# Layer 0's second weight matrix multiplied in split parts, and the node-type products in row layout

## What was changed

1. Layer 0's W2: the first half of the rows for heads 2 to 5, and all rows for heads 6 and 7, go through the split path. The ELU output of such a head is itself split into `ehi` (ACT) and `elo` (DVE). ACT adds the bias to the aggregated sums of heads 0 to 6 (`z_out`, six activations a head); DVE did it before. The order of the `hi` and `lo` steps on ACT and DVE changes to fit. The last head's halves are taken by column half.
2. Layer 1's types: the node features become the stationary operand and the sum comes out by rows. Three of the four half-chunks of each of types 2 to 5 are split; the rest stays in fp32. The result is copied, transposed by PE and copied again. The one-hot matrices of the edges are made after the types.
3. In `out_W` and in the first product of both parts of layer 3 the lo·hi products of the first column half come last (`late`), and only they wait for the low part of the left side.
4. The second column half of the GAT outputs and of layer 3's last product is read by DVE directly from PSUM; in layer 2 the last W2 chunk pair is taken by column half.

```diff
+        for i in range(FIRST + 1, H0):
+            SPLIT += [(L0W1[i, a], h) for a in range(2) for h in range(2)]
+            if i - LAG >= W2FIRST:
+                SPLIT += [(L0W2[i - LAG, 0], h) for h in range(2)]
+        SPLIT += [(L0W2[H0 - 2, a], h) for a in range(2) for h in range(2)]
+        SPLIT += [(L0W2[H0 - 1, a], h) for h in range(2) for a in range(2)]
...
+        FT, TSLOTS = 2, 3
+        TYPED = [(t, a, h) for t in range(FT, TYPES - 1) for a, h in ((0, 0), (0, 1), (1, 0))]
+        TYPED += [(TYPES - 1, a, h) for a, h in ((0, 0), (1, 0), (0, 1))]
...
+                if late:
+                    for j in range(m):
+                        product(left_hi, hi_of(k), j, j == 0, False)
+                    for j in range(m):
+                        product(left_hi, lo_of(k), j, False, False)
+                    pe.wait_ge(ev(late[0]), late[1])
+                    for j in range(m):
+                        last = product(left_lo, hi_of(k), j, False, j == m - 1)
...
+            def w2_half(g, a, h, n):
+
+                pe.wait_ge(ev("elu_lo"), elu_parts(g, a))
+                split_half(AC[:, h, 0:HALF], n, h, False, g == H0 - 1 and a == 1, ehi, elo)
...
+            g = H0 - 1
+            for h in range(2):
+
+                for a in range(2):
+                    w2_half(g, a, h, L0W2[g, a])
+                if h == 0:
+                    edge_transposes(2)
+                    edge_transposes(3)
...
+            def turn_nodes(h):
+                pe.wait_ge(ev("nodes"), h + 1)
...
+                for k in range(3 * h, 3 * h + 3):
+                    last = pe.transpose(block_of(TP, k), tmp[:, 0, k * P:(k + 1) * P], ident[:, :])
+                last.then_inc(ev("nodes_T"), 1)
...
             for a in range(2):
                 pe.wait_ge(ev("hT"), a + 1)
                 dense(halves(HP), left_h, L1M[a], range(3 * a, 3 * a + 3), a == 0, a == 1)
+                if a == 0:
+                    turn_nodes(1)
...
+            def z_out(g):
+
+                act.wait_ge(ev("summed"), g + 1)
+                act.wait_ge(ev("elu"), g)
+                for k in range(KT):
+                    c = g * KT + k
+                    ins = act.activation(tmp[:, 0, k * P:(k + 1) * P], block_of(TP, k), ACT.Identity, bias=biasT[:, c:c + 1])
+                ins.then_inc(ev("z"), 1)
...
             for g in range(3, H0):
+                if g - LAG >= W2FIRST:
+                    lo_chunk(L0W2[g - LAG, 0])
                 if g < H0 - 1:
-                    lo_chunk(L0W1[g + 1, 0])
+                    lo(L0W1[g + 1, 0], 0)
                 dots(g)
                 if g < H0 - 1:
-                    lo_chunk(L0W1[g + 1, 1])
-                elu_in(g - 1)
+                    lo(L0W1[g + 1, 0], 1)
                 scores(g)
+                zmin(g - 1)
+                if g < H0 - 1:
+                    lo(L0W1[g + 1, 1], 0)
+                weights(g)
+                if g < H0 - 1:
+                    lo(L0W1[g + 1, 1], 1)
+                else:
+                    lo_chunk(L0W2[g - 1, 0])
                 elu_end(g - 1)
-                weights(g)
+                if g - 1 >= W2FIRST:
+                    elu_lo(g - 1, 0)
...
-            elu_in(H0 - 1)
-            elu_end(H0 - 1)
+            g = H0 - 1
+            elu_lo(g - 1, 1)
+            lo(L0W2[g - 1, 1], 0)
+
+            count["z"] = g
+            elu_in(g)
+            lo(L0W2[g - 1, 1], 1)
+            lo(L0W2[g, 0], 0)
+            elu_end(g)
+            lo(L0W2[g, 1], 0)
+            for a in range(2):
+                elu_lo(g, a)
+            for a in range(2):
+                lo(L0W2[g, a], 1)
```

More of the change, by code:

```diff
@@ L37 @@
 FIRST = 2
+W2FIRST = 2
 LAG = 2
@@ L164, in build @@
         xlo = parts[:, 4 * CHUNK + D:4 * CHUNK + 2 * D]
+        ehi = parts[:, 4 * CHUNK + 2 * D:4 * CHUNK + 3 * D]
+        elo = parts[:, 4 * CHUNK + 3 * D:4 * CHUNK + 4 * D]
         ohk = bias[:, 0:4, :].rearrange("p a b -> p (a b)").bitcast(BF16).rearrange("p (t n) -> p t n", t=ET)
@@ L199, in hidden_bank, with half_3 @@
             return (TP if n < 6 else SB)[:, n % 2, :]
+        def half_3(w, h):
+            return w[:, :, h * HALF:(h + 1) * HALF]
         def cols(buf):
@@ L211, in three, with typed_until, type_slot @@
             return ap.rearrange("p (k n) -> p k n", n=P)
+        FT, TSLOTS = 2, 3
+        TYPED = [(t, a, h) for t in range(FT, TYPES - 1) for a, h in ((0, 0), (0, 1), (1, 0))]
+        TYPED += [(TYPES - 1, a, h) for a, h in ((0, 0), (1, 0), (0, 1))]
+        def typed_until(engine, k):
+            t, a, h = TYPED[k]
+            if h == 0:
+                engine.wait_ge(ev("typed"), sum(1 for u in TYPED[:k + 1] if u[2] == 0))
+            else:
+                engine.wait_ge(used, L1T[t, a] + 1)
+        def type_slot(k, j):
+            c = (2 * (k % TSLOTS) + j) * 3 * HALF
+            return parts[:, c:c + 3 * HALF].rearrange("p (k c) -> p k c", k=3)
+        xm_hi, xm_lo = (parts[:, TSLOTS * CHUNK + j * D:TSLOTS * CHUNK + (j + 1) * D] for j in range(2))
         raw_landed = [sem(f"raw_landed{i}") for i in range(RAW)]
@@ L262, in build, with loads_of @@
         SPREAD = (1, 2, 3)
+        def loads_of(g):
+            return sum(1 for u in range(g % 3, g + 1, 3) if u not in SPREAD)
         def vrow(g):
@@ L302, in chunk_part, with elu_parts @@
         def chunk_part(n):
-            return 0 if n in [L1D["out_W", 0]] + [L0W1[i, 0] for i in range(H0)] + [L3W[y, r, 0] for y in (1, 2) for r in range(REL)] else 1
+            return 0 if n in [L1D["out_W", 0]] + [L0W2[i, 0] for i in range(H0)] + [L0W1[i, 0] for i in range(H0)] + [L3W[y, r, 0] for y in (1, 2) for r in range(REL)] else 1
+        def elu_parts(g, a):
+            if g < H0 - 2:
+                return g - W2FIRST + 1
+            return H0 - 2 - W2FIRST + 2 * (g - (H0 - 2)) + a + 1
         def first_halves(k):
@@ L459, in dense, with split_half, product @@
                 last.then_inc(used, 1)
-            def split_half(o, n, h, start, stop):
+            def split_half(o, n, h, start, stop, left_hi=xhi, left_lo=xlo, late=None):
                 k = SPLIT.index((n, h))
-                a = chunk_part(n)
+                a, m = chunk_part(n), shape_of(n)[0]
                 pe.wait_ge(ev("lo_made"), k + 1)
[L466 to L471, removed]
+                def product(x, w, j, first, final):
+                    kt = m * a + j
+                    return pe.matmul(o, x[:, kt * P:(kt + 1) * P], w[:, j, :], start=start and first, stop=stop and final)
+                if late:
[6 more added lines that the diff above has]
+                        last = product(left_lo, hi_of(k), j, False, j == m - 1)
+                else:
+                    for j in range(m):
+                        product(left_hi, hi_of(k), j, j == 0, False)
+                        product(left_hi, lo_of(k), j, False, False)
+                        last = product(left_lo, hi_of(k), j, False, j == m - 1)
                 if h == 0:
@@ L558, in w2 @@
                     pe.wait_ge(ev("cnt_out"), 1)
+                if (n, 0) in SPLIT:
+                    for h in range(2):
+                        w2_half(g, a, h, n)
+                    return
                 if a == 0:
@@ L566, in w2, with w2_last @@
                       "h2_half" if final and a == 1 else None)
+            def w2_half(g, a, h, n):
+                pe.wait_ge(ev("elu_lo"), elu_parts(g, a))
+                split_half(AC[:, h, 0:HALF], n, h, False, g == H0 - 1 and a == 1, ehi, elo)
+            def w2_last(g, ns, between=None):
+                pe.wait_ge(ev("elu"), inner(g) + 1)
+                for h in range(2):
+                    for a in range(2):
+                        n = ns[inner(g) if g < G0F else g - G2, a]
+                        k = shape_of(n)[0]
+                        if h == 0:
+                            wait_chunk(n)
+                        for j in range(k):
+                            c = (k * a + j) * P
+                            last = pe.matmul(AC[:, h, 0:HALF], elbuf(g)[:, c:c + P], half(w_of(n)[:, j, :], h),
+                                             start=False, stop=a == 1 and j == k - 1)
+                        if h:
+                            last.then_inc(used, 1)
+                        elif a:
+                            last.then_inc(ev("h2_half"), 1)
+                    if h == 0 and between:
+                        between()
             def gat_final(g):
@@ L654, in _ @@
             turn(H0 - 1)
-            w2(H0 - 2, 0, L0W2[H0 - 2, 0], False, False)
+            g = H0 - 2
+            w2_half(g, 0, 0, L0W2[g, 0])
             aggregate_T(H0 - 1)
-            w2(H0 - 2, 1, L0W2[H0 - 2, 1], False, False)
+            w2_half(g, 0, 1, L0W2[g, 0])
+            w2(g, 1, L0W2[g, 1], False, False)
             edge_transposes(0)
             edge_transposes(1)
[L660 to L663, removed]
+            g = H0 - 1
+            for h in range(2):
```

(169 more changed lines are left out.)

53 lines of the change are left out of this document (31 added, 22 removed).

## The computation

```python
# layer 0: graph attention with 8 heads; h @ W2 sums over all heads
h = elu(gat_conv(x, src, dst, W1, a_src1, a_dst1, b1, H1, D))   # W1 768 x 6144
out = gat_conv(h, src, dst, W2, a_src2, a_dst2, b2, 1, D)       # W2 6144 x 768
# layer 1: a weight matrix for each of 6 node types, then messages over edges
all_h = jnp.einsum('ni,tio->tno', x, W_type)
h = jnp.take_along_axis(all_h, node_types[None, :, None], axis=0)[0]
h = h + b_type[node_types]
m_in = jnp.concatenate([h[row], h[col]], axis=1)
m = jax.nn.relu(m_in @ msg_W1 + msg_b1) @ msg_W2 + msg_b2
# every layer
x = _layernorm(x + layer(x))
```

## Baseline

| what | value |
|---|---|
| time before, median of 3 | 441.49 us (440.58 to 445.21) |
| the profiled execution, its own time | 440.78 us |
| its span | 438.7 us |
| PE busy | 415.8 us (95%) |
| DVE busy | 241.1 us (55%) |
| ACT busy | 144.6 us (33%) |
| granted PE clock, mean | 0.996 |
| share of PE in the chain that ended last | 66%, and 20% issue |

### One profiled run, no edit

How to read it: one execution, slowest core, us unless ns; L and a number is a source line. 1 busy time by engine, 2 the same in 40 slices (tenths; PEclk the granted TensorE clock), 3 DMA queues, 4 the chain that set the end, 5 groups by cost and what they waited for, 6 DMA issues and landing times.

```text
span 438.7 us, 6030 instructions
## 1 busy us (share of the span) xinstructions
PE 415.8 (95%) x2336; PEld 337.6 (77%) x2336; DVE 241.1 (55%) x539; ACT 144.6 (33%) x210; POOL 14.2 (3%) x25
## 2 busy tenths in 40 slices
PE   6989999999999999999999989999999989988993
PEld 3566877877866799998589979995455669987962
DVE  4877778669332587220054443152685645558855
ACT  2033625524113410001058863101124227374421
POOL 1440000000000000000000000000000000000000
PEclk9999999999999999999999999999999999999998
DMA  8999999999978409999981004493999937600000
GB/s 282 386 398 402 392 401 394 389 403 392 358 236 282 150 3 368 378 401 365 342 295 58 1 1 145 145 323 143 280 349 332 408 119 276 228 0 1 1 0 36
DMA packets 40767, 108.17 MB, mean 247 GB/s; under 512 B 4266, under 2 KB 4887, under 8 KB 40484
## 3 DMA queue, kind: packets, MB, share of 16 engines
q1 hardware_dynamic: 40308, 107.78, 67.4%
q10 hardware_dynamic: 432, 0.02, 0.1%
HBM read 107.40 MB, written 0.39 MB: 246 GB/s over the span
## 4 chain that ended last, share of the span: by engine, by line
PE 66%; issue 20%; DVE 9%; ACT 3%; DMA 1%; POOL 0%; POOLq 0%; DVEq 0%; ACTq 0%
PE AC L456 16%; PE AC L699 11%; PE HP L456 7%; PE TP L552 3%; PE HP L470 2%; PE HP L471 2%; PE AC L757 2%; PE HP L469 2%; PE HP L448 2%; PE HP L787 2%; PE SB L803 2%; PE TP L787 2%; PE SB L456 2%; PE TP L748 2%; PE SB L748 1%
## 5 line engine op out<-in xcount | busy, mean ns | idle before, releaser
L456 PE MATMUL AC<-raw,elT 128*128 128x384 f32 x256 | 85.8, 486 | 0.0
L1322 DVE TENSOR_TENSOR parts<-raw,parts 128x1152 fp32r<-128x1152 f32 x46 | 60.4, 1355 | 22.2 <-ACT parts L1004 21.8
L456 PEld LDWEIGHTS AC<-raw,elT 128*128 128x128 f32 x256 | 47.1, 190 | 29.3 <-issue 0.7
L1004 ACT ACTIVATE parts<-raw 128x1152 fp32r<-128x1152 f32 x46 | 51.1, 1158 | 5.8 <-PE HP L471 5.8
L699 PE MATMUL AC<-lay,raw 128*128 128x128 f32 x432 | 48.9, 275 | 0.0
L699 PEld LDWEIGHTS AC<-lay,raw 128*128 128x128 f32 x432 | 48.5, 192 | 0.2 <-issue 0.2
L456 PE MATMUL HP<-raw,xT 128*128 128x384 f32 (+1 forms) x108 | 41.8, 534 | 0.3 <-ACT xT L993 0.3
L469 PE MATMUL HP<-parts 128*128 128x384 f32 x102 | 36.8, 360 | 2.3 <-issue 1.0
L471 PE MATMUL HP<-parts 128*128 128x384 f32 x102 | 34.2, 335 | 0.0
L470 PE MATMUL HP<-parts 128*128 128x384 f32 x102 | 34.1, 335 | 0.0
L456 PEld LDWEIGHTS HP<-raw,xT 128*128 128x128 f32 x108 | 19.8, 191 | 16.0 <-issue 8.9
(11 more groups left out here) (257 smaller groups left out, 590.4 us busy)
## 6 DMA issues: line engine op xcount, KB each, us to landing
raw<-L_gnn_W_dram SPq DMA_DIRECT2D x42, 1152.0 KB, 12.5
raw<-L_gnn_W_type_dram SPq DMA_DIRECT2D x12, 1152.0 KB, 6.8
raw<-L_gnn_W_dram SPq DMA_DIRECT2D x16, 768.0 KB, 5.9
raw<-L_gnn_msg_W_dram SPq DMA_DIRECT2D x6, 1152.0 KB, 14.2
raw<-L_gnn_agg_W_dram SPq DMA_DIRECT2D x4, 1152.0 KB, 7.1
G<-L_gnn_a_src_dram SPq DMA_DIRECT2D x7, 384.0 KB, 9.6
G<-L_gnn_a_dst_dram SPq DMA_DIRECT2D x7, 384.0 KB, 11.7
raw<-L_gnn_W_dram SPq DMA_DIRECT2D x6, 384.0 KB, 5.8
```

The costliest lines, as they stand in the source:

```text
L456: last = pe.matmul(o, left(kt), w[:, j, a:b], start=start and j == 0, stop=stop and j == k - 1)
L1004: act.activation(hi_of(k), half_of(k), ACT.Copy).then_inc(ev("hi_made"), 1)
L1322: dve.tensor_tensor(lo_of(k), half_of(k), hi_of(k).bitcast(F32), ALU.subtract).then_inc(ev("lo_made"), 1)
```

## On the chip

Run time stayed within half a per cent, down by 0.44%.

The changed kernel takes 439.70 us (median of 20 runs, 437.97 to 441.65), the kernel before 441.45 us (median of 20, 440.46 to 445.44). The ratio is 0.9956 with a 95% interval of 0.9940 to 0.9972: 0.44% faster, where 2.3% was forecast. In the profiled execution the span is 438.2 us at a mean granted clock of 0.987 (before: 438.7 us at 0.996). PE busy fell from 415.8 to 408.6 us, but waits gave most of that back, and the end moved by half a microsecond only.

A forecast was written before the change was run, and what follows sets the result against it. PE was taken as the limit, as long as DVE and ACT keep up. The terms -6.0 + 1.5 - 6.1 + 2 - 1.5 = -10.1 us gave 431.4 us; predicted 431.5 us, range 427.5 to 437.5 us.

The forecast's parts named there:

- A split chunk costs 3.12 us instead of 3.87: Layer 0's W2 on PE: each split chunk saves 0.75 us against fp32; eight chunks, 6.0 us less.
- DVE will be busy about 14 of a head's 15 us; tight but it fits: Layer 0: with two more lo steps of about 1.35 us a head, DVE still keeps up with PE.
- 1 to 2 us of waiting in the last head: End of layer 0: the last head's lo steps share a queue with its ELU; +1.5 us in the sum.
- The types: Layer 1: 24 half-chunks by rows, 12 of them split, take 42.0 us instead of 48.1; 6.1 us less.
- their return price: Layer 1's types: transposes and copies of the result give back about 2 us.
- The late low parts and the halves read from PSUM save 1.5 us: Four or five handovers get shorter, by an estimated 1.5 us together.
- The strongest way to the other side: PE waits some 2 us in each of last five heads and four types, about 443 us; slower by over 1%: 0.04.

The follow-up runs named there:

- the first four kernels: Changed kernel with: head 6's order moved, 0.9796; 18 matmuls of ones, 0.9893; head 6's order plus layer 3's copy moved, 0.9735; heads 6, 7 in fp32, 0.9773.

## Afterwards

### Why the prediction was wrong

The main cause of the small gain is one wait at the end of layer 0. PE stops 4.58 us for the low part of head 6's ELU output, and the idle time drops the granted clock from 2.4 to 1.2 GHz, which costs 2.6 us more in the work behind it (1.8 us in a second trace of the same kernel). With nothing but the order of DVE's and ACT's steps around head 6 changed, the wait shrank to 0.26 us, the clock there stayed at full level, and the types began 7.68 us earlier. That kernel took 434.99 us, 0.9796 of the kernel before beside it, where the whole change took 439.70 us and 0.9956. With 18 matmuls of ones put into the wait, head 6's products began when they did (127.33 against 127.27 us), but the clock did not fall, and the following stretch took 8.16 us instead of 10.77.

Taken stage by stage, from the two profiled executions, -10.1 us forecast and -0.5 us found in the span:

| stage | forecast, us | found, us |
|---|---|---|
| up to the turn of head 7 (heads 2 to 5 in parts) | -3.0 | -2.5 (124.82 to 122.36) |
| from there to the end of W2 (heads 6 and 7 in parts) | -3.0 + 1.5 | +6.5 (18.69 to 25.18) |
| types, from first to last product | -6.1 | -5.7 (50.53 to 44.87) |
| transposes and copies of their result | +2 | +1.2 (17.05 to 18.22, to the first gather) |
| handovers shortened | -1.5 | 0.0, of which +1.6 in layer 3's end |

Of the 9.6 us that are missing, 8.0 lie in the second row.

- "A split chunk costs 3.12 us instead of 3.87" came close: in heads 2 to 5 it took 3.20 us, and a head 14.92 us instead of 15.66. For heads 6 and 7 the kernel with the better order spends 16.52 us without its waits (18.21 less 0.26, 0.20 and 1.23) where the kernel before spent 18.69, so four chunks there saved 2.2 us of the 3.0 forecast.
- "DVE will be busy about 14 of a head's 15 us; tight but it fits" was right in its conclusion for heads 2 to 5: PE has no wait in them. DVE was busy 17.0 of 20 us there (80 to 100 us; 13.05 before), which is 12.7 us of a head; 14 was too much.
- "1 to 2 us of waiting in the last head", 1.5 us in the sum, is the step that failed: the waits at the end of layer 0 came to 5.81 us. The wait for head 7 was 1.23 us as forecast. But head 6's was not looked for at all: its W2 follows just behind head 5's, so its ELU, which the kernel before ended ahead of head 7's weights, had to pass the scores, the exponential and the weights of head 7 and both low parts of W2. The prediction added up DVE's busy time and took that for the queue's delay; DVE stood idle 2.85 us (1.54 and 1.31) in the middle of the chain that PE waited for.
- The sum had no term for the clock. A wait of several microseconds on PE was priced at its length; here the wait of 4.58 us cost its length and 1.8 to 2.6 us more.
- The types were right within half a microsecond, and their return price, put at 2 us, was 1.2 us.
- "The late low parts and the halves read from PSUM save 1.5 us" fell: the reading from PSUM in layer 3 puts a wait for DVE's dot products in front of ACT's copy of the turned weights, and the end, from that turn on, took 15.69 us instead of 14.11. With ACT's two copies exchanged, that stretch took 14.3 us. The rest of the kernel gained 1.6 us, about what was put for all handovers together: 0.27 us between W2 and the types, 0.57 from the first gather to layer 2, 0.10 in layer 2 and 0.68 in layer 3 ahead of that turn.
- The strongest way to the other side, PE waiting some 2 us in each of the last five heads and four types, came about in the last two heads only (4.58 and 1.23 us), and not in the types. Its price was added up wrongly as well: nine such waits are 18 us, which on 431.4 us gives about 449 us and not 443.

The Trainium skill, TensorE: Matmul & The Clock Gate, "What's actually happening", tells that the array's clock is lowered by default and released by activity. The traces of this kernel agree around the wait: 0.50 behind 4.58 us of idle time, in both traces taken, and 1.00 with that time filled. Near 250 us, where in three traces of related kernels the clock fell as well, beside gaps of only 0.18 and 0.58 us, no run shows what lowered it.

### What to carry to other kernels

Where work moves to engines that feed PE, add up the chain that PE waits for, step by step in the order of each queue, with the idle time in it; busy time of an engine says that the work fits, not that it comes in time. Look above all at the place where a steady loop ends, because steps that were far from PE's need inside the loop come close to it there. And price a long wait on PE with what the clock does behind it: 4.58 us brought the lower level here, 1.23 us did not. If the wait can't be removed, spare matmuls in it can keep the clock, as 18 of them did here.

### What was not expected of the hardware

In three of the traces, of the kernel with the order moved, of the one with ones in the wait and of the one with heads 6 and 7 in fp32, the granted clock fell below 1.00 between 250 and 260 us (0.66, 0.84 and 0.83), where PE was busy but for gaps of 0.18 and 0.58 us. The transposes, copies and products from there to layer 2's start took 41.6 us instead of 39.2 us in the first of them (251.45 to 293.07, against 251.70 to 290.93 with layer 3's copy moved too). The other traces of this study have the same gaps and the full clock there. What decides it stays open. The 2.4 us that it cost there are more than some of the effects that were looked for here. The kernel before may not be free of it: of its seven executions beside the first four kernels, two took 444.80 and 446.67 us at mean clocks of 0.990 and 0.987, the other five 441.87 to 442.97 us at 0.994 to 0.997; where the clock fell in those two no trace shows.
